# An attention loop with a written order for each engine, loads in small pieces, and mask rows waited for in sets

## The diff under test

- WINDOW becomes one list for each engine. The order of TensorE, ScalarE, VectorE, GpSimd and SyncE is a string of letters for one period of eight steps (r a ring tile, k `scs`, g `aug`, u a score unit or e its exponential, v `values`); with each letter stands the step and item at which it begins. The bank of a ring tile follows from TensorE's list alone.
- The last score unit of a period uses PSUM slot 1 instead of 0, and the waits for free slots follow.
- Keys and queries of a head are loaded in 12 pieces instead of 3, and copies of the queries two at a time. There are then 86 transfers issued by SyncE in a period instead of 60, with the same bytes.
- Mask rows of a step have three semaphores, one for each set of copies. A score unit waits for a set where it first needs it, and sets are issued in the order of their need.
- GpSimd's `masks` waits for the copy of two steps back to `b_stage` instead of for that step's row transfers.

```diff
+STEPS = BH * NC
+
+
+def copy_set(c, k):
+
+    return 0 if k < 2 else 2 if c == 3 and k < 4 else 1
+
+
+def set_sizes(c):
+
+    return [sum(copy_set(c, k) == n for k in range(copies_of(c))) for n in range(3)]
+
+
+def first_units(c):
+
+    out = {}
+    for u in range(units_of(c)):
+        for kind, j, q, w, at in banks_of(c)[u]:
+            out.setdefault(copy_set(c, {"C": 0, "L": 1}.get(kind, j // 3)), u)
+    return {u: n for n, u in out.items()}
+
+
+def slot_of(v):
+
+    return 1 if v == UNITS_B - 1 else v % SLOTS
+
+
+PIECES_H = 12
+LOAD_COPIES = 2
+
+
+def items_of(eng, letter, s):
+
+
+    c = chunk_of(s)
+    tiles = [("loc", s, r, 0) for r in range(2)] + [("S", s, r, kk) for r in range(4) for kk in range(c + 1)]
+    copies = [k for n in (0, 1, 2) for k in range(copies_of(c)) if copy_set(c, k) == n]
+    return {"PE k": [("scs", s)], "PE r": tiles, "PE g": [("aug", s)],
+            "PE u": [("unit", s, u) for u in range(units_of(c))], "PE v": [("values", s, g) for g in range(c + 1)],
+            "ACT k": [("scs", s)], "ACT g": [("aug", s)], "ACT e": [("unit", s, u) for u in range(units_of(c))], "ACT s": [("sums", s)],
+            "DVE r": tiles, "DVE c": [("choose", s)], "DVE m": [("mark", s)], "DVE f": [("final", s)],
+            "POOL c": [("choose", s)], "POOL m": [("mark", s)], "POOL a": [("add", s)], "POOL f": [("final", s)],
+            "POOL h": [("vh", s)] if s % NC == 0 else [],
+            "POOL x": [("rows", s)] + [("scatter", s, t) for t in range(2)] if s % BODY == 0 else [],
+            "SP g": [("augdma", s, k) for k in copies], "SP t": [("store", s)],
+            "SP q": [("qload", s, k) for k in range(0, copies_of(c), LOAD_COPIES)],
+            "SP h": [("hload", s, n) for n in range(PIECES_H)] if s % NC == 0 else []}[eng + " " + letter]
+
+
+ORDER = {
+    "PE": ("ruuuvrruruurrrguururrvurrurruurrvkruruurrururuvrrugururvrurkuuruvrurururruuruvrrruuurrvurugruukuvrru"
+            "urururvrrvrurrururukururruuruvrgruuurvurrguuurvkkruururuguvrrruurururruvurrurvkruururruugvurrurruruu"
+            "rgvrurukrurururruvrr",
+            {"r": (3, 5), "u": (0, 0), "v": (-1, 0), "g": (2, 0), "k": (4, 0)}),
+    "ACT": ("eeeseeegeeeeseeekeeeeeesgeeeeekeeeeeeeeseeeeegkeeeeeeeseeeekeeeeegeeeegeeekkeeeegeseeeeeeekeeeeegees"
+            "eeegeekeeees",
+            {"e": (0, 0), "s": (-1, 0), "g": (2, 0), "k": (4, 0)}),
+    "DVE": ("rrrrrrrmrrrrrrrrrfrrrrrrrrcrrrrmrrrrrrrfrrrcrrrrmcrrrrrmrrfrrrrrrrrrcfrrmrrrrfrccrrmrrrrrrrfmrrrrrcr"
+            "rfrrrrrrmrrrrrrrcrrf",
+            {"r": (3, 5), "m": (3, 0), "f": (3, 0), "c": (4, 0)}),
+    "POOL": ("xxmafcmafcmchamfhacfmafccmafmafcmacfx",
+            {"x": (0, 0), "m": (3, 0), "a": (3, 0), "f": (3, 0), "c": (4, 0), "h": (4, 0)}),
+    "SP": ("hhhhhhthhhhhhgggtgtqqqggggtqqqggqqtqqgggggghhhhhhhhhhhhggggqggggqttggqgqtgqgqg",
+            {"h": (4, 0), "t": (-2, 0), "g": (2, 0), "q": (3, 0)}),
+}
+
+
+def window_items(eng):
+
+
+    letters, first = ORDER[eng]
+    turn = {}
+    for x, (s0, n0) in first.items():
+        turn[x] = iter([it for s in range(s0, s0 + 3 * BODY) for it in items_of(eng, x, s)][n0:])
+    return [next(turn[x]) for x in letters.replace(" ", "")]
+
+
+WINDOW = {eng: window_items(eng) for eng in ORDER}
+
+
+def cut(eng, w):
+
+    lo, hi = -BODY * w, STEPS - BODY * w
+    return [it for it in WINDOW[eng] if lo <= it[1] < hi and (it[0] not in ("rows", "scatter") or 0 <= w < BH // 2)]
+
+
 FORMED = ("scs", "loc", "S", "aug")
-
-
-def timed_ring(steps):
...
-LAG, SCS_AHEAD, PARTS, TO_QUEUE, LANDING = 1.6, 2.8, 2.8, 1.0, 6.0
-def window_items():
...
-WINDOW = window_items()
...
+def ring_of(w):
+
+
+    fixed = isinstance(w, int) and not 1 <= w < BH // 2
+    items = cut("PE", w) if isinstance(w, int) else WINDOW["PE"]
+    return Ring(OWNERS[w if fixed else 1]).after(items).at
 
 
...
-        aug_in = [sem(f"b_aug_in{i}") for i in range(4)]
+        aug_in = [[sem(f"b_aug_in{i}_{n}") for n in range(3)] for i in range(4)]
...
-        LOADS = 3 * 16
+        LOADS = PIECES_H * 16
...
-        def windows(eng, run):
-
-
-            run(-1, cut(-1))
-            run(0, cut(0))
+            return LEAD.formed + (BH // 2 - 1) * FULL.formed + Ring({}).after(cut("PE", BH // 2 - 1)).formed
+
+        def windows(eng, name, run):
+
+
+            run(-1, cut(name, -1))
+            run(0, cut(name, 0))
             with eng.Fori(1, BH // 2 - 1) as w:
-                run(w, WINDOW)
-            run(BH // 2 - 1, cut(BH // 2 - 1))
-            run(BH // 2, cut(BH // 2))
+                run(w, WINDOW[name])
+            run(BH // 2 - 1, cut(name, BH // 2 - 1))
+            run(BH // 2, cut(name, BH // 2))
 
...
-            def head_load(w, r):
+            def head_load(w, r, n):
 
                 p, head = r // NC % 2, w * HEADS_W + r // NC
-                q = d["qp_d"][bass.ds(head, 1), :, :].rearrange("o r t -> r o t")
-                k = d["kp_d"][bass.ds(head, 1), :, :].rearrange("o r t -> r o t")
-                wait(sp, s_full, units_before(w, r - NC))
-                land(sp, landed["S"])
-                sp.dma_start(Q[p][0:QK, :].unsqueeze(1), q).then_inc(kq_in[p], 16)
-                sp.dma_start(K[p][0:QK, :].unsqueeze(1), k).then_inc(kq_in[p], 16)
-                sp.dma_start(KW[p][0:QK, :].unsqueeze(1), k[:, :, 0:T]).then_inc(kq_in[p], 16)
-
-            def step_load(w, r):
-
-                c, m, nc_, head = chunk_of(r), r % 4, copies_of(chunk_of(r)), w * HEADS_W + r // NC
-                q = d["qp_d"][bass.ds(head, 1), :, c * CH:(c + 1) * CH].rearrange("o r t -> r o t").to_broadcast([QK, nc_, CH])
-                wait(sp, s_full, units_before(w, r - 3))
-                land(sp, landed["S"])
-                sp.dma_start(QX[m][0:QK, 0:nc_ * CH].rearrange("p (k t) -> p k t", k=nc_), q).then_inc(qx_in[m], 16)
-
-            def place_rows(w, r):
-
-                m = r % 4
-                sp.wait_ge(stage_ok, count(w, r) + 1)
-                for g, (k0, n) in enumerate(copy_groups(chunk_of(r))):
-                    for k in range(n):
-                        sp.dma_start(QX[m][QK:P, (k0 + k) * CH:(k0 + k + 1) * CH],
-                                     stage[r % 2][32 * k:32 * k + 32, g * CH:(g + 1) * CH]).then_inc(aug_in[m], 16)
+                t, k = divmod(n, PIECES_H // 3)
+                dst, src = (Q[p], K[p], KW[p])[t], d["qp_d" if t == 0 else "kp_d"][bass.ds(head, 1), :, :].rearrange("o r t -> r o t")
+                lo, hi = k * CH, TK if t == 1 and k == NC - 1 else (k + 1) * CH
+                if n == 0:
+                    wait(sp, s_full, units_before(w, r - NC))
+                    land(sp, landed["S"])
+                sp.dma_start(dst[0:QK, lo:hi].unsqueeze(1), src[:, :, lo:hi]).then_inc(kq_in[p], 16)
+
+            def step_load(w, r, k):
+
+                c, m, head = chunk_of(r), r % 4, w * HEADS_W + r // NC
+                n = min(LOAD_COPIES, copies_of(c) - k)
+                q = d["qp_d"][bass.ds(head, 1), :, c * CH:(c + 1) * CH].rearrange("o r t -> r o t").to_broadcast([QK, n, CH])
+                if k == 0:
+                    wait(sp, s_full, units_before(w, r - 3))
+                    land(sp, landed["S"])
+                sp.dma_start(QX[m][0:QK, k * CH:(k + n) * CH].rearrange("p (k t) -> p k t", k=n), q).then_inc(qx_in[m], 16)
+
+            def place_rows(w, r, k):
+
+                c, m = chunk_of(r), r % 4
+                g, k0 = next((g, k0) for g, (k0, n) in enumerate(copy_groups(c)) if k0 <= k < k0 + n)
+                if k == 0:
+                    sp.wait_ge(stage_ok, count(w, r) + 1)
+                    land(sp, landed["S"])
+                sp.dma_start(QX[m][QK:P, k * CH:(k + 1) * CH],
+                             stage[r % 2][32 * (k - k0):32 * (k - k0) + 32, g * CH:(g + 1) * CH]).then_inc(aug_in[m][copy_set(c, k)], 16)
 
...
+                if s % NC == 0 and (kind == "scs" or kind == "loc" and r == 0):
+                    pe.wait_ge(kq_in[p], (w + s // BODY + 1) * LOADS)
                 if kind == "scs":
-                    if s % NC == 0:
...
-                wait(pe, exp_ok, unit - (2 if v else 0))
+                wait(pe, exp_ok, unit - (1 if v in (1, UNITS_B - 1) else 2))
                 if u == 0:
                     pe.wait_ge(qx_in[m], loads_through(w, s))
-                    pe.wait_ge(aug_in[m], augs_through(w, s))
-                out, segs = S[v % SLOTS], banks_of(c)[u]
+                if u in first_units(c):
+                    n = first_units(c)[u]
+                    pe.wait_ge(aug_in[m][n], augs_through(w, s, n))
+                out, segs = S[slot_of(v)], banks_of(c)[u]
...
-                wait(act, aug_in[(s - 2) % 4], augs_through(w, s - 2))
+                for n in range(3):
+                    if set_sizes(chunk_of(s - 2))[n]:
+                        wait(act, aug_in[(s - 2) % 4][n], augs_through(w, s - 2, n))
...
```

(98 more changed lines are left out.)

## The program it belongs to

```python
k_c = k.reshape(B, H, T // 16, 256) @ Wck        # blocks of 16 keys, compressed
s_b = q @ k_c.T / scale                          # masked to blocks that lie before the query
out_c = softmax(s_b) @ v_c
_, top_idx = top_k(s_b, 4)                       # four blocks per query
out_s = softmax(q @ k[tokens of the four blocks].T / scale, causal) @ v[those tokens]
out_l = softmax(q @ k.T / scale, window of 32 back, causal) @ v
out = (g0 * out_c + g1 * out_s + g2 * out_l) @ Wo
return x + out + experts(xn)                     # top 2 of 8, capacity 2048, 256 -> 1024 -> 256
```

## Where the time went without the edit

| | before |
|---|---|
| time, median of 3 | 4571.54 us (4567.53 to 4584.97) |
| time of the profiled execution | 4588.57 us |
| its span | 4586.4 us |
| busy: TensorE matmul | 3849.0 us (84%) |
| busy: VectorE | 2612.2 us (57%) |
| busy: ScalarE | 2309.0 us (50%) |
| busy: GpSimd | 1503.9 us (33%) |
| mean granted clock | 0.951 |

### One profiled run, no edit

One profiled execution on the slowest core, in us unless ns is written; L12 is line 12 of the kernel. 1 busy time (PEld: TensorE's weight loads), 2 busy tenths in 40 slices (PEclk: granted clock), 3 DMA queues, 4 the chain that ended last, 5 costly groups with the idle time before them and its releaser, 6 DMA issues. The chain is left out here.

```text
span 4586.4 us, 94333 instructions
## 1 busy us (share of the span) xinstructions
PE 3849.0 (84%) x24565; PEld 2109.3 (46%) x24916; DVE 2612.2 (57%) x7568; ACT 2309.0 (50%) x4381; POOL 1503.9 (33%) x3256
## 2 busy tenths in 40 slices
PE   8997548888888888888888888888868999999953
PEld 6665223343344344344433434343435666666633
DVE  3333737777777777777777777777743222222233
ACT  2221336677677777677677667776761222222200
POOL 2231223333433343344334334333431111111146
PEclk9888779999999999999999999999998999999976
DMA  5444394353444434344443434343345444444456
GB/s 166 151 156 140 92 60 103 91 119 96 102 97 116 103 95 120 95 103 103 114 103 91 117 97 102 96 119 91 103 109 146 157 144 144 144 144 144 139 195 203
DMA packets 436680, 551.26 MB, mean 120 GB/s; under 512 B 95697, under 2 KB 313873, under 8 KB 436433
## 3 DMA queue, kind: packets, MB, share of 16 engines
q1 hardware_dynamic: 419856, 514.60, 42.7%
q0 software_dynamic: 16576, 34.17, 2.7%
HBM read 329.20 MB, written 187.92 MB: 113 GB/s over the span
## 5 line engine op out<-in xcount | busy, mean ns | idle before, releaser
L1176 ACT ACTIVATE b_pr<-b_scores 128x512 f32<-128x512 f32 (+1 forms) x2816 | 1538.1, 590 | 730.0 <-PE b_scores L1108 309.2
L1224 DVE TENSOR_REDUCE b_bm<-b_ring 128x32 f32<-128x512 f32 (+3 forms) x2560 | 1427.3, 602 | 390.3 <-PE b_ring L1070 362.7
L1070 PE MATMUL b_ring<-b_k,b_q 96*128 96x512 bf16 (+3 forms) x2560 | 848.6, 354 | 93.3 <-DVE b_bm L1224 52.1
L1129 PE MATMUL b_acc_sel<-b_pr,b_vh 128*32 128x512 f32 (+3 forms) x5120 | 746.5, 547 | 3.3
L1108 PE MATMUL b_scores<-b_qx,b_k 128*128 128x512 bf16 (+3 forms) x2273 | 717.7, 346 | 5.1 <-ACT b_pr L1176 1.7
L1598 ACT ACTIVATE c_hT<-c_bank,c_b 128x512 f32<-128x512 f32 x256 | 175.9, 687 | 724.5 <-PE c_bank L1567 724.5
L1070 PEld LDWEIGHTS b_ring<-b_k,b_q 96*128 96x128 bf16 x2560 | 237.5, 97 | 504.9 <-DVE b_bm L1224 271.9
L1315 POOL TENSOR_TENSOR b_bsel<-b_bm,b_aug 128x192 f32<-128x192 f32 (+3 forms) x256 | 229.5, 897 | 722.2 <-DVE b_bm L1224 712.9
L1567 PE MATMUL c_bank<-c_xT,c_w 128*128 128x512 f32 x1024 | 449.7, 598 | 8.4 <-DVE c_xT L1606 8.4
L1577 PE MATMUL c_bank<-c_w,c_hT 128*128 128x256 f32 x2048 | 450.6, 381 | 0.0
L1129 PE MATMUL b_acc_rest<-b_pr,b_vh 128*32 128x160 f32 (+3 forms) x2944 | 326.8, 338 | 139.3 <-ACT b_pr L1176 137.1
(11 more groups left out here) (174 smaller groups left out, 4816.0 us busy)
## 6 DMA issues: line engine op xcount, KB each, us to landing
accS_d<-b_accS_s SPq DMA_DIRECT2D x192, 256.0 KB, 2.2
b_qx<-qp_d SPq DMA_DIRECT2D x64, 576.0 KB, 7.9
accB_d<-b_accB_s SPq DMA_DIRECT2D x256, 128.0 KB, 2.4
b_qx<-b_stage SPq DMA_DIRECT2D x960, 32.0 KB, 1.9
c_ac<-accS_d SPq DMA_DIRECT2D x104, 256.0 KB
b_k<-kp_d SPq DMA_DIRECT2D x64, 408.0 KB, 7.0
qp_d<-a_qpart SPq DMA_DIRECT2D x192, 128.0 KB
kp_d<-a_kpart SPq DMA_DIRECT2D x192, 128.0 KB
```

The source lines that it names most:

```text
L1070: i = pe.matmul(out[:, 0:n], Q[p][0:QK, q0 + r * P:q0 + (r + 1) * P], K[p][0:QK, kk * CH:kk * CH + n], start=True, stop=not edge)
L1129: i = pe.matmul(out, VH[p][:, j, :], pr, start=value_starts(c)[g, kind, j, q], stop=False, tile_position=(0, col), skip_group_check=True)
L1176: act.activation(PR[gpar][:, at:at + wd], S[v % SLOTS][:, 0:wd], ACT.Exp).then_inc(exp_ok, 1)
L1224: dve.tensor_reduce(bm[par][:, r, 32 * kk:32 * kk + n // G], out[:, 0:n].rearrange("p (n g) -> p n g", g=G), AX.X, ALU.max).then_inc(reduc ...
```

## A guess before measuring

TensorE was taken to bound the attention loop, with only its idle time winnable. Two waits, 4.1 us, plus 1.0 won less 0.6 given back made 4.5 us per period, 144 us over 32 periods: 4430 us, range 4330 to 4550.

## On the chip

The edit saved 6.0% of the run time.

| | before | after |
|---|---|---|
| time, median of 4 | 4571.16 us | 4302.91 us (4286.25 to 4306.19) |
| ratio to before, 95% interval | | 0.9401 (0.9369 to 0.9432) |
| span of the profiled execution | 4586.4 us | 4303.0 us |
| TensorE busy in the span | 3849.0 us | 3772.2 us |
| mean granted clock | 0.951 | 0.933 |

What follows compares the result with a forecast made beforehand.

Steps and rivals of the forecast that it cites:

- TensorE bounds, and only its idle time can be won: Attention loop: TensorE busy 680.8 of 800 us; no matmul is taken away, so only 13.2 us idle per period can go.
- The two waits named for removal: TensorE's waits for mask rows at a step's first score unit and for an exponential at the period's end: together 4.1 us per period.
- seam: Period boundary, where a score unit reuses the preceding unit's bank and waits for its exponential; slot 1 ends this, 1.7 us per period.
- The orders' own share: Written order shortens waits for reduced ring banks and a group's last exponential: 1.0 us won, 0.6 us given back per period.
- The 0.6 us for new waits: Attention loop: shifting one engine's order opens new waits, giving back 0.6 us per period.
- Adding the terms: Attention loop: waits taken as separate savings and summed, net 4.5 us per period, 144 us over 32 periods.
- The added transfers move nothing: SyncE issues 86 instead of 60 transfers per period; at 0.6 us each, 52 of 89 us, which fits.
- The strongest way to the slower side: SyncE's in-order queue brings rows and loads late; four of eight step starts wait 2.2 us: 4722 us; chance of slower 0.14.

Runs made afterwards that it cites:

- the parts alone: Changed kernel's small loads, three mask-row sets and slot 1, but every engine in the one common list's order of the kernel before: 4628.85 us, ratio 1.0067.

## Review

### Why the prediction had the direction right and the size wrong

The forecast was 4430 us, 4330 to 4550; measured were 4302.91 us against 4571.16 us before. The main cause of the measured gain, 268 us or 6.0%, is the written orders together with the split of the mask rows into sets; each gives little without the other. With large loads throughout, the orders without sets and slot gave 1.2% (4551.69 us), sets and slot in the common order 1.5% (4495.66 us), and all of these together 7.4% (4254.63 us), each by its ratio to the kernel before as measured beside it. In the full change, putting only the single set back left a gain of 0.3% (ratio 0.9966), and putting only the values back to two score units after their group left none (1.0051). So the orders of the engines, the place of the values and the time at which rows are due belong together. The small loads are no part of the gain, since the kernel was faster without them.

What the orders win was read from TensorE's waits. They put the values of a group mostly three to five score units after its last, where the common order had exactly two. With three slots, the third unit has had to wait for that exponential already. TensorE waited 2.9 us per period for exponentials ahead of values before, and not at all after. One number in the kernel before, three units instead of two, gave 2.3% (4602.03 to 4489.95 us); it also placed the copies of the sums, the stores and `vh` one unit later. What the sets win: a step of the last chunk of a head has six copies of its queries, and so six row transfers; in one of the two such steps of a period SyncE's list sends the last two late, behind a store and three loads. With one set TensorE stood 6 to 7 us per period for them (58.8 us in 800), and its busy time rose by 2.0 us per period at a lower mean clock (0.94 against 0.97); with three it did not wait for rows at all.

Point by point:

- TensorE bounds, and only its idle time can be won: right in kind. Idle time fell from 13.2 to 6.9 us per period. But busy time also fell, from 75.2 to 73.2 us, with the same matmuls. So idle time was not the ceiling. Nor did the clock give this, as it was lower (0.97 against 1.00). Records of matmuls overlap: in the changed kernel, from 1538.79 to 1540.09 us, they last 0.38 us and start 0.21 to 0.22 us apart, so a start that is late by up to some 0.16 us opens no gap. Such delays are the likely reason, but they were not measured. They fit the kernel with the values put back in TensorE's list, whose busy time was 77.4 us at a clock of 0.98.
- The two waits named for removal, mask rows 2.4 and seam 1.7 us per period: both are gone in the changed kernel. As a price of their own they were too high. With the sets and the slot in the common order (and GpSimd's changed wait) the kernel took 4495.66 against 4568.82 us, 73 us by the medians and 69 by the ratio, not 131. Rows were still waited for (10.1 us in 800) and the wait for ring banks held by VectorE grew from 14.1 to 20.7 us.
- The orders' own share, 1.0 us won and 0.6 given back per period, net 0.4: this is the step that failed, with the assumption that busy time stays. In the changed kernel the wait ahead of values, 2.9 us, went entirely, the wait for `b_stage`, 0.9 us, too, and the waits for VectorE's banks fell by 0.2 us; the keys' wait took 1.7 us back. That is 2.3 us net, and 2.0 us of busy time come on top: 4.3 us where 0.4 had been put. The later values (with sums, stores and `vh`) were worth 107 us by the ratio in the kernel before, where all of the orders had been given 13 us (0.4 times 32). The 0.6 us for new waits was a guess that no row bore.
- Adding the terms: wrong in both directions. Sets and slot gave 1.5%, later values 2.3%, and both in the common order 0.8% instead of 3.8%. Orders alone gave 1.2% and the parts alone lost 0.7%, but together they gave 6.0%. A sum of waits holds only if the waits do not feed each other; here other waits changed each time that one was removed. That the forecast of the two named waits, 4.1 us per period, fits the rows of the changed kernel is therefore partly luck.
- The added transfers move nothing, since 52 of 89 us of issue fit: wrong. With head and query loads large again and all else kept, the kernel took 4254.63 us, ratio 0.9255 against 0.9401. The small loads cost some 67 us, 2.1 us per period. The twelve pieces of a head went out over 5.7 to 7.4 us, where the three loads of the kernel before mostly took about 1.3 us, and TensorE waited 1.7 us per period for the keys, a wait that neither the kernel before nor the one with large loads has. The loads of a head and of the query copies were put back together, so their shares are known only from this wait.
- The strongest way to the slower side, four step starts waiting 2.2 us each for a queue that is late: it did not come in the full change. A form of it did come where the written orders ran without the sets, as one wait of 6 to 7 us per period.

Not settled: which further part of the written orders (VectorE's, GpSimd's, ScalarE's, or how ring tiles are grouped) makes the rest of the gain. The common order with sets, slot, large loads and later values took 4533.42 us (0.9923), the written orders with the same parts 0.9255. So 6.7% lie between one common order with values at three units and orders of their own, and 5.9% when the common order has its values at two units (0.9848). They differ in many places at once, and no run took one engine's order alone, ScalarE's or VectorE's, back. Slot 1 and GpSimd's changed wait were never put back alone either.

### What to carry to other kernels

In a software pipeline over several engines that is limited by waits of about a microsecond, do not add up waits as savings: a wait that is removed alone may come back in the next row, and an order that relies on a split of its waits loses nearly all without it. Look first for the item that waits for the newest result of another engine; one more unit of distance gave 2.3% in the kernel before. Measure it again after every other change: with sets and slot in the common order the same unit cost 0.75% (0.9848 to 0.9923). Time pieces of a load apart from the rest of a change: here the same change was 1.5% faster with the loads left whole.

### What the runs showed of the hardware

A stop of TensorE costs more than itself. In the changed kernel it stood 4.28 us until 1544.82 us. In the windows of that stretch the granted clock then fell to 0.52, about the lower level of 1.2 GHz, with TensorE fully busy:

```profile
1540.00:1545.00 5.00, 0.72 (x8) 0.37 (x6) 1.52 (x3) 1.23 (x3) 3.63 (x4) 1.00 0.41 84
1545.00:1548.00 3.00, 3.00 (x13) 1.17 (x16) 2.47 (x5) 1.68 (x3) 0.82 (x4) 0.52 0.00 0
1548.00:1551.00 3.00, 2.94 (x28) 1.26 (x25) 1.83 (x7) 1.93 (x3) 0.00 (x0) 0.91 0.00 0
1551.00:1560.00 9.00, 8.94 (x76) 4.27 (x69) 8.53 (x22) 8.10 (x17) 3.97 (x6) 1.00 0.46 123
```

The matmul of 512 columns that took 0.38 us at 1539.22 us took 0.63 us at 1545.42 us. With one set of rows, after the stop of 6.01 us that ended at 1590.87 us, the clock was 0.50 from 1590.8 to 1593.8 us. Over 1500 to 2300 us the mean clock was 1.00 in the kernel before, whose idle time came in waits of at most 2.5 us, and 0.97 in the faster kernel, whose idle time comes in fewer and longer ones. With one set of rows it was 0.94. The Trainium skill's page "TensorE: Matmul & The Clock Gate", in "Part 1: The HAM clock gate", says that the gate grants either half or all of the 2.4 GHz, by how busy TensorE has been; the 0.52 after the stop and the 1.00 later agree.

Smaller transfers did not land in proportion. A 96 KB piece of `b_q` landed 2.0 us after its issue in the changed kernel, the whole 384 KB in 3.6 us with large loads (5.6 us in the kernel before), and 32 KB of rows in 1.8 us. The Trainium skill's page "DMA: Bandwidth & Descriptors", in "Anatomy of one DMA", puts about 2.0 us of fixed cost on each transfer of GpSimd's path. The 1.8 us for 32 KB from SyncE's queue is near it.

VectorE stopped once per period ahead of `b_rep` without a releaser in the profile: 2.2 us at most in the kernel before, 4.2 us with its values one unit later, and 6.0 us in the common order with sets and later values. In that last case the stop at 1702.8 to 1708.6 us lay where SyncE had just issued the large loads of a head. Whether the two are linked was not tried.
